# Two chained layers ordered batch by batch: scale and shift of the first layer moved from GpSimd to VectorE, and the order of the work on five engines changed

**Profile.** One profiled execution on the slowest core, in us unless ns is written; L12 is line 12 of the kernel. 1 busy time (PEld: TensorE's weight loads), 2 busy tenths in 40 slices (PEclk: granted clock), 3 DMA queues, 4 the chain that ended last, 5 costly groups with the idle time before them and its releaser, 6 DMA issues.

```text
span 223.6 us, 5922 instructions
## 1 busy us (share of the span) xinstructions
PE 177.2 (79%) x2466; PEld 143.2 (64%) x2466; DVE 150.8 (67%) x438; ACT 111.9 (50%) x226; POOL 69.7 (31%) x76
## 2 busy tenths in 40 slices
PE   0288889999999999809949897898689778899750
PEld 0187323975689459809937786865578477789650
DVE  3884799899679684997686899935204558047275
ACT  2252887435361896134234979736940599322100
POOL 1448471910300395824093000004710000805110
PEclk9999999999999999965997879999659998599985
DMA  5739900000000007202011000000100000100336
GB/s 131 252 105 269 300 1 0 4 0 0 3 0 3 1 0 274 104 0 77 17 50 50 3 3 3 3 0 16 38 21 0 0 0 3 32 3 19 96 111 186
DMA packets 16314, 12.17 MB, mean 54 GB/s; under 512 B 2480, under 2 KB 13776, under 8 KB 16288
## 3 DMA queue, kind: packets, MB, share of 16 engines
q1 hardware_dynamic: 15216, 11.09, 16.4%
q0 software_dynamic: 512, 0.66, 1.1%
q10 hardware_dynamic: 560, 0.05, 0.2%
HBM read 8.33 MB, written 3.47 MB: 53 GB/s over the span
## 4 chain that ended last, share of the span: by engine, by line
PE 46%; DVE 19%; ACT 15%; POOL 8%; issue 8%; DMA 2%; SPq 0%; POOLq 0%; DVEq 0%; ACTq 0%
PE bank L843 6%; PE bank L731 6%; ACT xn L608 4%; PE bank L676 3%; PE bank L826 3%; PE bank L665 3%; PE bank L865 3%; PE bank L711 3%; POOL rstd L384 2%; PE bank L833 2%; PE bank L745 2%; DMA x<-in_L_attn_x 2%; DVE s L1183 2%; PE bank L891 2%; ACT xn L594 2%
## 5 line engine op out<-in xcount | busy, mean ns | idle before, releaser
L731 PE MATMUL bank<-xn,ebuf 128*128 128x129 f32 x256 | 32.3, 291 | 6.7 <-ACT s L517 6.7
L731 PEld LDWEIGHTS bank<-xn,ebuf 128*128 128x128 f32 x256 | 31.8, 206 | 7.3 <-ACT s L517 6.9
L510 ACT ACTIVATE ebuf<-bank,nlse 128x512 f32<-128x512 f32 x32 | 21.2, 687 | 6.9 <-PE bank L718 5.0
L449 POOL DMA_INDIRECT rows_g<-ebuf,idx_store x8 | 7.5, 933 | 36.7 <-ACT ebuf L614 34.9
L442 POOL DMA_INDIRECT ebuf<-rows_xn,idx_load x8 | 7.5, 938 | 35.9 <-DVE idx_store L1305 33.7
L383 POOL TENSOR_SCALAR veps<-mv 128x4 f32<-128x4 f32 (+1 forms) x10 | 2.9, 290 | 36.1 <-DVE mv L1025 30.5
L665 PE MATMUL bank<-cst,xn 128*128 128x128 f32 x36 | 7.3, 345 | 7.9 <-DVE xn L1031 4.1
L517 ACT ACTIVATE s<-bank 128x129 f32<-128x129 f32 x16 | 4.3, 274 | 17.3 <-PE bank L731 17.3
L936 PE MATMUL bank<-w,ebuf 128*80 128x128 f32 x64 | 9.9, 312 | 3.3 <-DVE ebuf L1356 1.5
L384 POOL TENSOR_TENSOR rstd<-veps,neghalf 128x4 f32<-128x4 f32 (+1 forms) x10 | 11.6, 1165 | 0.8
L936 PEld LDWEIGHTS bank<-w,ebuf 128*80 128x80 f32 x64 | 8.4, 174 | 4.6 <-DVE ebuf L1356 1.7
(11 more groups left out here) (231 smaller groups left out, 473.2 us busy)
## 6 DMA issues: line engine op xcount, KB each, us to landing
w<-in_L_ffn_w SPq DMA_DIRECT2D x1, 2048.0 KB, 8.2
x<-in_L_attn_x SPq DMA_DIRECT2D x4, 256.0 KB, 5.0
rows_g<-zeros SPq DMA_DIRECT2D x1, 1024.0 KB, 12.3
rows_xn<-xn SPq DMA_DIRECT2D x4, 256.0 KB, 2.3
picked_room<-rows_g SPq DMA_DIRECT2D x4, 256.0 KB, 4.1
cst<-in_consts SPq DMA_DIRECT2D x1, 772.5 KB, 6.9
out<-x SPq DMA_DIRECT2D x3, 256.0 KB, 2.3
b2r<-in_L_ffn_b SPq DMA_DIRECT2D x1, 320.0 KB, 3.2
```

What stands on the lines that cost most here:

```text
L510: act.activation(ebuf[:, half % 2, j, :], psum(f"S{b}.{h}.{j}")[:, :], ACT.Exp, bias=nlse[:, TB * b + j:TB * b + j + 1], scale=1.0 / PSCAL ...
L731: ins = pe.matmul(ob[:, 0:D + 1], ebuf[:, half % 2, j, P * i:P * i + P], xn[:, TB * b + j, :], start=(j == 0), stop=(j == TB - 1))
```

**Timings so far.**

| what | value |
|---|---|
| time, median of 3 (lowest to highest) | 224.06 us (223.31 to 226.6) |
| the profiled execution: time, span | 225.54 us, 223.6 us |
| busy: PE, PE weight load, DVE, ACT, POOL | 177.2, 143.2, 150.8, 111.9, 69.7 us |
| mean granted TensorE clock | 0.907 |
| chain of waits, share of span: PE, DVE, ACT, POOL | 46%, 19%, 15%, 8% |
| DMA | 12.17 MB, mean 54 GB/s |

**Computes.**

```python
def attn0(x):                       # x: (2, 1024, 128), after a layernorm
    logp = log_softmax(x); p = exp(logp)
    kl = sum(p * logp, -1)[:, :, None] - einsum('bid,bjd->bij', p, logp)
    return einsum('bij,bjd->bid', softmax(-kl), x)

def ffn0(x):                        # 64 tiles in 8 clusters, one tile picked per token
    ...                             # cluster and tile by argmax of calibrated scores
    comp = tanh(gelu(x @ compress_w1 + compress_b1) @ compress_w2 + compress_b2)
    hh = relu(einsum('ni,nig->ng', comp, spline_w1[tile]) + spline_b1[tile])
    mag = einsum('ng,ngo->no', hh, spline_w2[tile]) + spline_b2[tile]
    y = x + mag * directions[tile] * output_scale
    return layernorm(y) * norm_gamma + norm_beta

def attn1(x):                       # retention, 16 heads of 8, decay per head
    attn = einsum('bihd,bjhd->bhij', q, k) * decay / sqrt(8)
    y = einsum('bhij,bjhd->bihd', attn, v)
    return (groupnorm over time and head of y) @ W_o.T

def ffn1(x):                        # 8 experts, at most 80 tokens each, in order of tokens
    expert = argmax(x @ gate_w + gate_b)
    ...                             # gelu(x @ w1 + b1) @ w2 + b2, times the probability

for attn, ffn in ((attn0, ffn0), (attn1, ffn1)):
    h = layernorm(x)
    x = x + attn(h) * silu(ffn(h))
```

**Modification.** Layer 0: the scale and shift by gamma and beta leave GpSimd (two operations of 1,024 columns per batch) and become a part of VectorE's normalization, which now has two scalar_tensor_tensor per tile in the place of one tensor_scalar. The spline part is done per batch. On TensorE the 16 component matmuls leave the loop of the score blocks of half (0,1) and stand ahead of the probabilities of quarter 2; values(0,1) stands before the picked rows instead of after. On ScalarE the two silu operations move back: the first stands behind the first copy of half 2, the second behind all copies of half 3. Layer 1: batch 0's keys, chunk products and scores stand ahead of batch 1's input on TensorE, and VectorE, ScalarE and GpSimd are put in that order as well; the slot tokens stand behind the outputs of quarter 1, the outputs of quarter 2 and the scores of quarter 3 are interleaved with the experts, and the projection of quarters 0 and 1 stands ahead of the outputs of quarter 3. The lists of bank users follow. The three f16 passes and GpSimd's splits stay as they were.

```diff
@@ GpSimd
             for b in range(NB):
                 inv_sqrt(rstd[:, ts], mv[:, ts, 1], TB)
-                pool.wait_ge(yhat_ready, b + 1)
-                link(pool.tensor_tensor(y[:, ts, :], y[:, ts, :], bc(gamma[:, :].unsqueeze(1), [P, TB, D]), ALU.mult))
-                pool.tensor_tensor(y[:, ts, :], y[:, ts, :], bc(beta[:, :].unsqueeze(1), [P, TB, D]), ALU.add)\
-                    .then_inc(yaff_ready, 1)
             for q in range(NQ):
                 inv_sqrt(rstd[:, ts], mv[:, ts, 1], QT)
                 if q < 2:
                     pool.tensor_tensor(nmean[:, ts], nmean[:, ts], rstd[:, ts], ALU.mult).then_inc(nmr_ready, 1)
+                if q == 1:
+                    pool.wait_ge(consts_in, 16)
+                    pool.wait_ge(x2_ready, 2)
+                    link(pool.memset(dtab, 0.0))
+                    link(pool.tensor_scalar(dtab, dtab, K("gamma_c"), None, ALU.add))
+                    pool.memset(dtab.rearrange("p (e c) -> p e c", c=CB)[:, :, 0:1], 0.0).then_inc(dtab_ready, 1)
...
-            pool.wait_ge(yhat_ready, NB)
+            pool.wait_ge(yaff_ready, NB)
             pool.memset(vexp[1], 0.0).then_inc(vexp_cleared, 1)
-            (the wait and the three dtab operations, as above)
@@ ScalarE
             attention_exps(0, 1)
+            attention_copy(1)
             moved(act, "comp")
...
+            attention_exps(1, 0)
             act.wait_ge(negent_ready, 1)
             act.activation(nexp[:, :], negent[:, :], ACT.Exp, scale=-1.0).then_inc(nexp_ready, 1)
-            attention_copy(1)
-            attention_exps(1, 0)
             attention_exps(1, 1)
-            ffn_silu(0)
...
-            attention_copy(2)
-            ffn_silu(1)
+            attention_copy(2, range(1))
+            ffn_silu(0)
+            attention_copy(2, range(1, QT))
             normalize2(0)
             attention_copy(3, range(2))
             normalize2(1)
             attention_copy(3, range(2, QT))
+            ffn_silu(1)
...
@@ TensorE, layer 0
             scores(0, 0)
+            pe.wait_ge(ffn_in, 16 * 10)
+            for t in range(NT):
+                component(t)
             probabilities(2)
             probabilities(3)
...
             values(0, 0)
-            pe.wait_ge(ffn_in, 16 * 10)
-            scores(0, 1, two_components)
+            scores(0, 1)
+            values(0, 1)
             pick_rows()
-            values(0, 1)
@@ TensorE, layer 1
             token_values(0)
-            layer1_input(1)
-            keys_and_logits(1)
             chunk_keys_queries(0)
             for c in range(CT):
                 chunk_product(0, c)
+            chunk_scores(0)
+            layer1_input(1)
+            keys_and_logits(1)
+            chunk_keys_queries(1)
             count_experts()
             transposes("b1T", [b1raw[:, :]])
-            for k in range(QT):
-                tile_scores(0, k)
-            chunk_keys_queries(1)
-            outputs_and_scores(0)
+            chunk_outputs(0)
+            chunk_scores(1)
             token_values(1)
-            slot_tokens()
-            slot_columns()
             chunk_keys_queries(2)
             for c in range(CT):
                 chunk_product(1, c)
-            outputs_and_scores(1)
+            chunk_outputs(1)
+            slot_tokens()
+            chunk_scores(2)
+            slot_columns()
+            chunk_keys_queries(3)
             slot_rows()
             for e in range(4):
                 expert_hidden(e)
-            chunk_keys_queries(3)
-            for e in range(4):
-                if e == 2:
-                    norm_means(0)
-                expert_out(e)
+            norm_means(0)
+            for k in range(QT):
+                tile_outputs(2, k)
+                expert_out(k)
             for e in range(4, NE):
                 expert_hidden(e)
             norm_devs(0)
             for k in range(QT):
-                tile_outputs(2, k)
+                tile_scores(3, k)
                 expert_out(4 + k)
-            for k in range(QT):
-                tile_scores(3, k)
-            for k in range(QT):
-                tile_outputs(3, k)
             for q in (0, 1):
                 for i in range(QT):
                     project(q, i)
+            chunk_outputs(3)
             norm_means(1)
@@ VectorE
+            def ffn_affine(b, n):
+                tr = range(TB * b, TB * b + TB)
+                for t in tr:
+                    ins = dve.scalar_tensor_tensor(out=y[:, t, :], in0=y[:, t, :], scalar=mv[:, t, 0:1], in1=gamma[:, :],
+                                                   op0=ALU.subtract, op1=ALU.mult)
+                link(ins)
                 dve.wait_ge(rstd_ready, n)
                 for t in tr:
-                    ins = dve.tensor_scalar(y[:, t, :], y[:, t, :], mv[:, t, 0:1], rstd[:, t:t + 1], ALU.subtract, ALU.mult)
-                ins.then_inc(yhat_ready, 1)
+                    ins = dve.scalar_tensor_tensor(out=y[:, t, :], in0=y[:, t, :], scalar=rstd[:, t:t + 1], in1=beta[:, :],
+                                                   op0=ALU.mult, op1=ALU.add)
+                ins.then_inc(yaff_ready, 1)
...
-            for q in range(2):
-                residual(q)
-            nth = [residual(q) for q in (2, 3)]
-            for q in (2, 3):
-                normalize2(q, nth[q - 2])
-            decayed_keys(0)
-            decayed_keys(1)
...
+            spline(0)
+            affine = [ffn_stats(0)]
+            spline(1)
+            ffn_affine(0, affine[0])
+            affine.append(ffn_stats(1))
...
+            residual(0)
+            residual(1)
+            ffn_affine(1, affine[1])
+            second = [residual(2)]
+            decayed_keys(0)
             chunk_queries(0)
+            second.append(residual(3))
+            for q in (2, 3):
+                normalize2(q, second[q - 2])
             for c in range(CT):
                 chunk_product(0, c)
             chunk_states(0)
+            chunk_decays(0)
+            decayed_keys(1)
+            routing()
+            chunk_queries(1)
             dispatch_positions()
-            chunk_decays(0)
-            chunk_queries(1)
             slot_masks()
             chunk_decays(1)
-            slot_indices()
             chunk_queries(2)
             for c in range(CT):
                 chunk_product(1, c)
             filled(dve, "y1")
-            gather_copies()
             chunk_states(1)
+            slot_indices()
+            chunk_decays(2)
+            chunk_queries(3)
+            norm_begin(0)
+            gather_copies()
             for e in range(4):
                 hidden_sum(e)
...
```

More of the change, by code:

```diff
@@ L229, in kernel_program @@
         onehot_ready = sem("onehot_ready")
-        yhat_ready = sem("yhat_ready")
         yaff_ready = sem("yaff_ready")
@@ L265, in kernel_program @@
         turns = {
-            0: ["xnT0", "xnT2", "oneT0", "oneT2"] + [f"S1.{h}.{j}" for h in range(2) for j in (2, 6)] + ["xn2T0", "xn2T2", "QT0", "b1T", "QT1",
+            0: ["xnT0", "xnT2", "oneT0", "oneT2"] + [f"S1.{h}.{j}" for h in range(2) for j in (2, 6)] + ["xn2T0", "QT0", "xn2T2", "QT1", "b1T",
                 "QT2", "QT3", "eo0", "eo1", "eo2", "eo3"],
-            1: ["xnT1", "xnT3", "pT0", "pT2", "wT", "oneT1", "oneT3"] + [f"S1.{h}.{j}" for h in range(2) for j in (3, 7)] + ["xn2T1", "xn2T3", "KT0", "KT1", "vtok3", "KT2",
-                "xgT0", "h0", "h2", "KT3", "h4", "h6", "s2_1"],
+            1: ["xnT1", "xnT3", "pT0", "pT2", "wT", "oneT1", "oneT3"] + [f"S1.{h}.{j}" for h in range(2) for j in (3, 7)] + ["xn2T1", "KT0", "xn2T3", "KT1", "vtok3", "KT2",
+                "KT3", "xgT0", "h0", "h2", "h4", "h6", "s2_1"],
             6: ["sc0", "sc2", "h0_0", "h0_2", "comp"] + [f"pick{i}" for i in range(0, NT // 2, 2)]
@@ L272, in kernel_program @@
             7: ["sigT", "sc1", "sc3", "h0_1", "h0_3"] + [f"pick{i}" for i in range(1, NT // 2, 2)]
-               + ["vtok0", "ktok1.0", "tot", "y0", "vtok2", "idxT1", "y1", "y2", "y3"],
+               + ["vtok0", "ktok1.0", "tot", "y0", "vtok2", "y1", "idxT1", "y2", "y3"],
         }
-        extra = {2: ["ktok0.0", "ktok1.2"], 3: ["ktok0.1"], 4: ["vtok1"], 5: ["ktok0.2"]}
+        extra = {2: ["ktok0.0"], 3: ["ktok0.1"], 4: ["vtok1"], 5: ["ktok0.2"]}
+        second = {2: ["ktok1.2"], 3: [], 4: [], 5: []}
         last = {2: ["s2_2"], 3: ["s2_3.0"], 4: ["gn1", "s2_3.1"], 5: ["gd1"]}
@@ L281, in kernel_program @@
                 head = [f"pT{2 * i - 3}"] + [f"A{t}" for t in range(i - 2, NT, 2)]
-            turns[2 + i] = head + extra[2 + i] + [f"KV0.{i}", f"R0.{i}", f"R1.{i}", f"KV1.{i}", f"R2.{i}"] + (["gd0"] if i == 3 else []) + [f"R3.{i}"] + last[2 + i]
+            turns[2 + i] = head + extra[2 + i] + [f"KV0.{i}", f"R0.{i}"] + second[2 + i] + [f"R1.{i}", f"KV1.{i}", f"R2.{i}"] + (["gd0"] if i == 3 else []) + [f"R3.{i}"] + last[2 + i]
         turn = {name: (b, n) for b, names in turns.items() for n, name in enumerate(names)}
```

(98 more changed lines are left out.)

**After the run.** Run time went up by 8.1%.

The changed kernel took 243.24 us (median of 4 runs, 241.19 to 243.65) against 225.33 us for the kernel before in the same session: a ratio of 1.081 with a 95% interval of 1.068 to 1.094. It is slower by 8%. Executions of one kernel fall into a faster and a slower group; ratios and intervals here compare the faster ones alone while times are medians of all, so a ratio need not be that of the two times beside it.

A forecast was written before the change was run, and what follows sets the result against it. Bound at the layers' seam by a chain through VectorE, GpSimd and ScalarE; 1 to 2 us at the masks, 3 to 4 at the end, 1 to 3 from retention, less 1 to 3 for the gather: 224 to 219 us, between 211 and 226.

The forecast's parts named there:

- The gather: Layer 1's expert slots: slot tokens wait for quarter 1's outputs, so the gather comes later; loss up to 4 us, 1 to 3 in the sum.
- The prediction's worst case: Whole kernel: the gather's whole 5 us delay and VectorE's 4.5 us land on the chain, end's gain kept; about 229 us.
- The end of layer 0: Seam of the layers: without GpSimd's passes, last copies 4 us earlier, TensorE's gap from 6.75 to about 3 us.
- Masks 1 to 2 us earlier: VectorE's slot masks in layer 1 (7.49 us) move forward only 1 to 2 us.
- the seam's gain: Where the two layers meet: 4 to 5 us given, of which 1 to 2 stay at the masks.
- The end and retention: Layer 1: projection leaves the chain, quarter 3 scores hide among experts, 3 to 4 us; shorter retention waits, 1 to 3 us.

**Why the prediction was wrong.**

The main cause of the loss is the place of the expert slots in the new order: slot tokens, slot columns and slot indices were put behind the outputs of quarter 1, the scores of quarter 2 and the states of batch 1, and the indirect-DMA gather that needs them started 23.1 us later (176.43 us after, 153.34 us before). With that one move made alone in the kernel before, the time went up by 8.1%, as with the whole change (8.1%); with that one move undone in the changed kernel, it took 229.3 us against 227.9 us for the kernel before, a ratio of 1.013 whose interval (0.998 to 1.029) holds 1.

**The gather (this step failed, by its size).** The prediction saw that the slot tokens would wait for the outputs of quarter 1, and priced it at 1 to 3 us in the sum and 5 us at the worst, since VectorE already waited 12.36 us for the gathered rows. The delay was 23.1 us, and the first use of the rows moved from 170.4 to 187.7 us, by 17.3 us. Two readings went wrong there. First, the work put in front was not added up: from the masks' readiness at 145.6 us, the trace after shows TensorE at keys and queries, chunk products and outputs until 164.1 us, then 6.7 us of slot tokens, then 3.84 us of scores ahead of the columns, which end at 175.0 us. The same list could be read from the trace before, where keys, products and outputs of that quarter fill 151.8 to 165.0 us. Second, the 12.36 us were taken for room. VectorE's wait was ended by TensorE's transposes of the gathered rows, and these stood in program order behind the outputs of quarter 1 and the scores of quarter 2; no engine waited for the gather's DMA. The last of its eight issues began at 162.07 us, and in the trace after a gather landed 2.3 to 2.6 us after its issue, so the rows were there at about 164.5 us (an estimate), and TensorE came to them at 170.4 us. The room was about 6 us. A delay of 23 us goes some 17 us beyond it, which is nearly the whole growth of the span, 18.1 us. The prediction's worst case would not have reached this either: its terms, 5 us for the gather and 4.5 for VectorE's work less 3 to 4 at the end, give 230 us (it says 229).

So the retention work of that quarter was the cover under which the gather ran. The change put the cover in front of the thing that it covered: after it, GpSimd idles 57.61 us for the indices, and then TensorE idles 10.81 us for the rows, since what comes next on it are the experts, which need them.

The gather was held back twice. With TensorE's and ScalarE's order put back in the changed kernel, but the slot indices on VectorE left behind the states of batch 1, the time of the one run was 236.7 us: the columns were ready by 152.5 us, and VectorE read them at 168.03 us, after a wait of 7.41 us for the outputs and a scan of 2.29 us.

**The end of layer 0 (right).** The prediction expected TensorE's gap to fall from 6.75 to about 3 us; it fell to 3.27. Without GpSimd's passes, four products into s took 1.14 us instead of 3.32, and TensorE's last attention values took 3.85 us instead of 6.68, at a granted clock of 1.00 instead of 0.56; in the gap ahead of them it was 1.00 instead of 0.69. With the scale and shift moved alone, the kernel took 217.0 us against 227.9, a ratio of 0.960: the move that the change is named after makes the kernel 4% faster. The gap was 0.98 us there, so the new order gives some of it back.

The Trainium skill, SBUF — State Buffer, section "SBUF: two separate sides", says that VectorE and GpSimd share one pair of ports as an exclusive lock, and that of a VectorE operation with two SBUF inputs and a GpSimd operation that reads SBUF the first to start holds it for its whole instruction while the other is blocked. The trace of the kernel before agrees: VectorE's operation of four columns per partition into ratio took 2.20 us while GpSimd scaled y and 0.16 us otherwise. The Trainium skill, Perfetto Trace Analysis, section "Optimizing Scalar/DVE Operations", warns that offloading between these two engines might not help because they share a port. The run with the move alone shows the other direction: taking the work back to VectorE made it 4% faster.

**Masks 1 to 2 us earlier (wrong, small).** The prediction kept 1 to 2 us of the seam's gain up to VectorE's slot masks; they start 0.5 us later. With the scale and shift alone they start 7.7 us earlier than before, so the new order gives that back: the second batch's scale and shift (5.2 us) and batch 0's keys stand ahead of the last residual, and batch 0's products, scan, four score evictions and batch 1's keys ahead of the masks. Putting all of layer 0's order back, with the slots early, won part of it: that kernel was 2.6% faster than before (interval 0.9 to 4.2%; by the medians of all its executions 1.3%). The prediction named the first of these orders and said rightly that the normalized input of batch 1 comes no earlier (it came 3 us later: its normalization ended at 119.5 us instead of 116.6).

**The end and retention (not borne out).** The prediction expected 3 to 4 us at the end, since the projection would leave the chain and scores would hide among the experts, and 1 to 3 us from shorter waits of retention. From the first gather to the end of the span it is 65.3 us instead of 70.3, but this is the room of about 6 us that the late gather used up: from TensorE's first use of the rows to the end it is 54.0 us instead of 53.2. The projection is still on the chain, with 1.79 us instead of 1.98.

Without the gather's term the prediction's sum is a gain of 6 to 8 us, some 3%. With the slots put back this gain is not there: the ratio of 1.013 has an interval that ends at 0.998. So the orders outside the slots cost about what the scale and shift won, some 8 us of it ahead of the masks. From the masks to the end it was 87.3 us with the slots put back and 87.7 before, each in one execution; with the picks put ahead as well it was 94.1 us, so the terms of the end and of retention cannot be told apart from the spread, and no run shows them.

The granted clock fell from 0.907 to 0.877, and it goes with the place of the slots: in the kernel before with only the slots moved it was 0.888, with the slots put back in the changed kernel 0.916. How much of the loss is the clock's was not measured; in the slot tokens alone it is about 2 us.

**What to carry to other kernels.**

Before a step with a long latency behind it (indices, then an indirect DMA, then dependent matmuls) is moved back in an engine's fixed order, add up the work that is put in front on every engine that the step passes through; a second engine with the same order holds it back as well when the first is mended. The room that a transfer has is the time from its landing to its first use, not the idle time of the engine that uses it last; ask what hides the latency now, and leave that behind the start of the transfer. A change of many orders is best tried in parts: here the move of one step to VectorE won 4%, the place of the slots in the same change lost 8%, and the other new orders took back about what the move had won.

**What the runs showed of the hardware.**

The same 32 matmuls of the slot tokens took 4.51 us before and 6.7 us after (164.07 to 170.80 us). The stretches of the changed kernel (us of length; busy us and count on PE, PEld, DVE, ACT, POOL; granted clock; DMA) show the lower level of 1.2 GHz up to 167 us:

```profile
158.00:164.00 6.00, 3.46 (x206) 3.32 (x208) 0.00 (x0) 1.83 (x6) 0.00 (x0) 0.50 0.02 5
164.00:167.00 3.00, 3.00 (x32) 1.48 (x25) 2.29 (x1) 0.60 (x1) 0.00 (x0) 0.50 0.00 0
167.00:171.00 4.00, 4.00 (x24) 2.25 (x23) 0.00 (x0) 0.59 (x2) 0.00 (x0) 0.80 0.02 4
```

Ahead of them TensorE was busy 3.46 of 6 us with the small matmuls of the outputs. In the kernel before the same matmuls ran at a granted clock of 1.00, so about 2 us of the slot tokens' time went with the lower level.
